# Edge stage: GpSimd's program unrolled, scatters and gathers alternating, indices read in place

### Which function is being tuned?

```python
hs = xs @ w_in2f_s / sqrt(B)                       # node messages, 128 values a node (1 + 3 times 32)
hv = einsum('nbc,bf->nfc', xv, w_in2f_v) / sqrt(B)
s, v = hs[idx_j], hv[idx_j]                        # the gather, one row of 512 bytes an edge
h   = softplus(f_ij @ W1 + b1) - LOG2
Wij = (h @ W2 + b2) * rcut_ij[:, None]             # the filters
edge = concatenate([t_s1 * Wf0, t_s2 * Wf1, t_v1 * Wf2, t_v2 * Wf3, ...])
agg = segment_sum(edge, idx_i, num_segments=n)     # the scatter-add, one row of 1024 bytes an edge
...
x = x + L1_gnn(relu(layernorm(x)))                 # two attention layers, each: project q, k, v;
                                                   # softmax over edges; aggregate; feed-forward
```

### What does the change do?

The two small index tiles and the copies into them go; gathers and scatters read their index column from the arrays `T.dst_ext` and `T.scat_i`, which stay in SBUF for the stage. GpSimd's loop over pairs of groups becomes straight-line code of all 20 groups. Within a group, scatter j of group g is followed by gather j of group g + 2; all waits for `summed_ready` and `msg_free` stand at the start of the group. Before, the order was four gathers of group g + 1, then four scatters of group g.

```diff
-    gather_i = sb("gather_i", [PARTS, 2, GROUP], I32)
-    scatter_i = sb("scatter_i", [PARTS, 2, GROUP], I32)
...
         def _(pool):
-            pooled = chip.sem("pool_done")
             pool.sem_inc(s["summed_free"], 2)
 
-            def gather(g, b):
+            def gather(g, j):
+                tile = g * GROUP + j
+                nc.gpsimd.indirect_dma_start(out=msg[:, g % 2, j], out_offset=None, in_=T.messages[:, :],
+                                             in_offset=bass.IndirectOffsetOnAxis(ap=T.dst_ext[:, tile + 1:tile + 2], axis=0),
+                                             bounds_check=N - 1).then_inc(msg_in[g % 2], 16)
+
+            def scatter(g, j):
+                tile = g * GROUP + j
+                if tile >= 2:
+                    pool.wait_ge(added[j % 2], tile // 2 * 16)
+                    pool.sem_inc(seen, 1)
+                if j == 1 and g > 0:
+                    pool.sem_inc(s["summed_free"], 1)
+                nc.gpsimd.indirect_dma_start(out=T.agg_l0[j % 2][:, :],
+                                             out_offset=bass.IndirectOffsetOnAxis(ap=T.scat_i[:, tile:tile + 1], axis=0),
+                                             in_=summed[:, g % 2, j], in_offset=None, bounds_check=N + PARTS - 1,
+                                             compute_op=ALU.add).then_inc(added[j % 2], 16)
+
+            for g in range(2):
                 pool.wait_ge(s["msg_free"], 1)
                 pool.sem_inc(s["msg_free"], -1)
-                nc.gpsimd.tensor_copy(gather_i[:, b], T.dst_ext[:, ds(g * GROUP + 1, GROUP)]).then_inc(pooled, 1)
...
+                    gather(g, j)
+            for g in range(GROUPS):
                 pool.wait_ge(s["summed_ready"], 1)
                 pool.sem_inc(s["summed_ready"], -1)
+                if g + 2 < GROUPS:
+                    pool.wait_ge(s["msg_free"], 1)
+                    pool.sem_inc(s["msg_free"], -1)
                 for j in range(GROUP):
...
-            gather(0, 0)
-            gather(1, 1)
-            scatter(0, 0, True)
-            with pool.Fori(0, GROUPS // 2 - 1) as i:
-                for k, b in enumerate((1, 0)):
-                    gather(i * 2 + k + 2, 1 - b)
-                    scatter(i * 2 + k + 1, b, False)
-            scatter(GROUPS - 1, 1, False)
+                    scatter(g, j)
+                    if g + 2 < GROUPS:
+                        gather(g + 2, j)
             for b in range(2):
                 pool.wait_ge(added[b], GROUPS * 32)
```

More of the change, by code:

```diff
@@ L714, in gather @@
+            for g in range(2):
                 pool.wait_ge(s["msg_free"], 1)
                 pool.sem_inc(s["msg_free"], -1)
-                nc.gpsimd.tensor_copy(gather_i[:, b], T.dst_ext[:, ds(g * GROUP + 1, GROUP)]).then_inc(pooled, 1)
-                pool.wait_ge(pooled, 1)
-                pool.sem_inc(pooled, -1)
                 for j in range(GROUP):
-                    nc.gpsimd.indirect_dma_start(out=msg[:, b, j], out_offset=None, in_=T.messages[:, :],
-                                                 in_offset=bass.IndirectOffsetOnAxis(ap=gather_i[:, b, j:j + 1], axis=0),
-                                                 bounds_check=N - 1).then_inc(msg_in[b], 16)
@@ L730, in scatter @@
                 for j in range(GROUP):
[L732 to L740, removed]
```

### What does the profiler show before the change?

The page is one execution under the profiler, slowest core; times in us unless marked ns, Lnnn a source line. Parts: engine busy times, 40 slices in busy tenths (PEclk is TensorE's granted clock), DMA queues, the critical chain, the costliest instruction groups (busy, mean ns, idle before and its releaser), DMA issues. The chain is left out here.

```text
span 4274.9 us, 59926 instructions
## 1 busy us (share of the span) xinstructions
PE 3037.6 (71%) x13010; PEld 2366.9 (55%) x13010; DVE 2071.2 (48%) x3710; ACT 1382.6 (32%) x1997; POOL 1759.4 (41%) x1485
## 2 busy tenths in 40 slices
PE   4973321555767989788499649798978849964933
PEld 3961211444556767666378545676766637854532
DVE  2542221654552222255566488442225565648877
ACT  2542320005763434333233102343433323310255
POOL 1336646371110024477378306001447737830621
PEclk9995555557778999899799859899989979985965
DMA  5754442006752222377344456222237744445567
GB/s 173 219 162 87 88 115 37 0 2 192 215 169 75 91 86 92 108 219 215 116 122 130 121 142 182 85 91 87 91 106 215 219 123 122 130 122 143 176 188 218
DMA packets 330470, 563.65 MB, mean 132 GB/s; under 512 B 166761, under 2 KB 178414, under 8 KB 312636
## 3 DMA queue, kind: packets, MB, share of 16 engines
q1 hardware_dynamic: 144338, 397.10, 30.8%
q0 software_dynamic: 186048, 165.69, 16.4%
HBM read 294.08 MB, written 282.70 MB: 135 GB/s over the span
## 5 line engine op out<-in xcount | busy, mean ns | idle before, releaser
L1624 PE MATMUL psP<-w_high,x_high 128*125 128x512 f32 x1920 | 777.9, 405 | 196.6 <-PEq L1620 195.4
L1624 PE MATMUL psP<-w_high,x_low 128*125 128x512 f32 x1920 | 765.8, 399 | 0.0
L1624 PE MATMUL psP<-w_low,x_high 128*125 128x512 f32 x1920 | 763.6, 398 | 0.0
L1576 DVE TENSOR_TENSOR x_low<-xT,x_high 128x1000 fp32r<-128x1000 f32 (+1 forms) x320 | 300.6, 940 | 735.8 <-DVEq L1574 735.8
L1624 PEld LDWEIGHTS psP<-w_high,x_high 128*125 128x125 f32 x1920 | 360.4, 188 | 342.3 <-issue 257.6
L1534 ACT ACTIVATE row<-psP 125x512 f32<-125x512 f32 x480 | 287.8, 600 | 802.8 <-ACTq L1533 802.8
L1568 POOL TENSOR_TENSOR row<-row,bias_row 125x512 f32<-125x512 f32 x160 | 206.5, 1291 | 783.7 <-POOLq L1567 783.7
L1624 PEld LDWEIGHTS psP<-w_high,x_low 128*125 128x125 f32 x1920 | 360.1, 188 | 93.2
L1624 PEld LDWEIGHTS psP<-w_low,x_high 128*125 128x125 f32 x1920 | 361.3, 188 | 85.5
L1524 ACT ACTIVATE x_high<-xT 128x1000 fp32r (+3 forms) x320 | 266.0, 833 | 165.2 <-ACTq L1519 137.8
L1816 POOL DMA_INDIRECT v_rows<-v,src_i x160 | 211.9, 1324 | 173.3 <-issue 163.5
(11 more groups left out here) (287 smaller groups left out, 5557.6 us busy)
## 6 DMA issues: line engine op xcount, KB each, us to landing
k<-row SPq DMA_DIRECT2D x160, 224.0 KB
q<-row SPq DMA_DIRECT2D x160, 224.0 KB
v<-row SPq DMA_DIRECT2D x160, 224.0 KB
attn_rows<-agg SPq DMA_DIRECT2D x40, 896.0 KB
x_rows<-x_rows SPq DMA_DIRECT2D x80, 448.0 KB
agg_l<-xT SPq DMA_DIRECT2D x40, 448.0 KB
agg<-xT SPq DMA_DIRECT2D x20, 896.0 KB
xin_d<-in_x SPq DMA_DIRECT2D x40, 448.0 KB
```

Source lines behind the costliest of these rows:

```text
L1576: nc.vector.tensor_tensor(x_low[:, b], xs, x_high[:, b], ALU.subtract).then_inc(s["split_ready"], 1)
L1624: last = nc.tensor.matmul(psP[k % 4][0:PARTS], x[:, b, c, j * PARTS:(j + 1) * PARTS], w[:, c], start=n == 0, stop=n == len(parts) - 1)
```

### How long did it take before?

| | before |
|---|---|
| time, median of 3 runs | 4272.48 us |
| the profiled execution, its own time | 4276.68 us |
| its span in the trace | 4274.9 us |
| mean granted TensorE clock | 0.827 of full speed |
| busy: TensorE / VectorE / ScalarE / GpSimd | 71% / 48% / 32% / 41% |
| stretch 300 to 745 us (edge stage): busy TensorE / VectorE / ScalarE / GpSimd | 139.75 / 105.61 / 108.14 / 265.95 us of 445 |
| same stretch: DMA engines' busy share, granted TensorE clock | 0.41, 0.53 |

### What was expected?

GpSimd was taken to bound the edge stage, 20.41 us per group of four tiles falling to 15.7: 4.7 us over 18 groups, 85 us, taken as 84, giving 4188 us; range 4172 to 4222 us in 8 cases of 10.

### Faster or slower?

Faster: a run takes 0.96% less time than it did.

| | before | after |
|---|---|---|
| time, median | 4269.81 us of 4 runs (4266.44 to 4273.11) | 4226.35 us of 4 runs (4221.54 to 4241.71) |
| the profiled execution, its own time; its span | 4276.68; 4274.9 us | 4241.71; 4240.0 us |
| first to last scatter starts | 310.6 to 741.2 us | 309.5 to 702.3 us |
| first load of the stage that reads the sums | 962.9 us | 924.5 us |

The ratio of after to before is 0.9904, 95% interval 0.9877 to 0.9932: about 41 us faster (43 between the medians), half of the 84 us forecast. In the profiled execution the edge stage is shorter by 37.8 us (702.3 - 309.5 against 741.2 - 310.6).

A forecast was written before the change was run, and what follows sets the result against it.

The forecast's parts named there:

- The copies cost about 1.8 us per group of four tiles: GpSimd, edge stage: index copies and their semaphores ahead of a group's first gather and first scatter, about 1.8 us, go.
- the 4.7 us a group: Edge stage: saving forecast for each of the 18 groups with gathers, 20.41 us falling to 15.7; 85 us together.
- The wait for the landing: GpSimd's third scatter waits 2.29 us for the first's landing; alternating gathers put the two 7.8 us apart, 0.8 us spare.
- the 6.99 us between scatters into the same table: Edge stage before: start to start from a group's first scatter to its third, which waits for the first one's landing.
- The other engines keep up with 15.7 us: Edge stage: chain from last gather over VectorE to ScalarE's evacuation takes 12.8 us, leaving 3 us of the 15.7 us period.
- The strongest way to the other side: Gathers between scatters delay landings: two scatters of one table need 11 us, period 22 us, about 4301 us; slower at 0.03.
- The unrolled program may wait for its instructions: GpSimd's straight-line code may cost some instruction fetch; with the first and last groups, 85 us saved was taken as 84.

### Why was the prediction right in direction and wrong in size?

The direction and the bound were right: GpSimd set the pace of the edge stage before and still does. The size was not: 84 us were forecast, about 41 came (ratio 0.9904), and 4226.35 us lie 4 us above the stated range, 4172 to 4222 us.

The main cause is that the edge stage also writes 1 MB of zeros per group to DRAM, for a later stage, and that these writes hold up the landing of scatters that are in flight; the forecast put them at nothing. In the changed kernel landings, counted from a scatter's issue, take up to 11.9 us in the steady part, where 6.7 us was the longest before; 14 scatters wait 52 us in all, one for each write of that stretch. With these writes moved to the next stage and nothing else changed, no landing in the steady part takes over 6.8 us, and the kernel takes 4184.43 us, 0.9782 of the kernel before.

- *The copies cost about 1.8 us per group of four tiles.* Right in kind, a little small: with the copies and the loop out and the old order kept, an undisturbed group takes 17.94 us against 20.22 us with them, 2.3 us. The two waits that the forecast names, 1.8 us here and 2.0 us for the landing, add up to 3.8 of the 4.7 us a group that it counts on; the total was sound all the same, as 20.22 us fall to 15.64 where no write disturbs a group. The kernel without copies and loop, in the old order, measured 0.9946 of the time before, about 23 of the 41 us. Part of its gain too was lost to the writes, which fell on scatters again once the period was shorter.
- *The wait for the landing, 2.3 us per group, is covered by the gathers, with 0.8 us to spare.* This is the step that failed: it took the 6.99 us between scatters into the same table for what a landing always needs. They were measured where the writes fell on the gathers; in the kernel before one was issued at 494.37 us, amid the gathers from 491.48 to 497.6 us and ahead of the scatter at 499.15 us. That is why this landing looked constant. With scatters issued every 3.9 us the writes always meet one: two scatters of one table were then 9.7 to 13.2 us apart instead of 7.8, and 0.8 us don't cover landings of up to 11.9 us. While the writes went on, a group took 19.04 us in the new order and 19.10 us in the old one without copies: the alternation brought nothing there. It shows where the writes are over, as 15.64 us per group against the 17.94 us of an undisturbed group in the old order. In the traces it is worth 14 us up to the first load of the stage that reads the sums (924.5 against 938.4 us), nearly all of it in the first group and behind the start of group 14, where the writes end.
- *The other engines keep up with 15.7 us.* Right: from group 1 on no first scatter of a group waited for their data while gathers went on, and with the writes moved 13 groups in a row took 15.87 us each.
- *The strongest way to the other side: gathers between scatters hold up the landings.* The symptom was right, later landings; the source was not. With the writes moved, the gathers stand in the same places and landings take 6.2 us (median; 6.8 at most).
- *The unrolled program may wait for its instructions.* No such wait was seen: the same straight-line program shows 0.30 us ahead of scatter after scatter once the writes are moved.

Without the writes the forecast nearly holds: with them moved in both kernels the change is worth 0.9782 / 0.9970 = 0.981, some 80 us (77 between the medians, 4261.73 and 4184.43 us), where 84 were forecast.

The Trainium skill ("DMA: Bandwidth & Descriptors", section "Issuing engines are not separate DMA queues") says that DMAs started by SyncE, ScalarE or GpSimd run on the same 16 DMA engines and interleave. By that rule SyncE's writes and GpSimd's scatters can get in each other's way, and the traces agree: 6.8 us for the longest landing without the writes, 11.9 us with them. Whether the 16 engines or the memory behind them held the scatters up, and how the engines divide their time between the two, was not measured.

### What carries over to other kernels?

A latency read from a trace belongs to what else ran at that moment; before a wait is called covered, look at which transfers of other queues the new order will put beside it. Here the row to look at was SyncE's, not GpSimd's. Bulk writes that nobody needs soon belong in a stage whose DMA engines are idle: 20 MB of zeros cost some 50 us beside the scatters of the changed kernel, 13 to 16 us beside those of the kernel before, and nothing measurable in the sorting stage, where the DMA engines had been busy for 0.06 of the time.

### What did the runs show of the hardware?

A burst of 1 MB issued on SyncE's queue made an indirect scatter of 125 rows of 1 KB land up to 11.9 us after its issue instead of 6.2. In all five kernels one scatter also waited 33 to 40 us while a broadcast load of 4.9 MB was under way; no run took that load away, so that it is the cause is likely but not shown. A scatter's issue on GpSimd took 2.0 us and a gather's 1.3 us in either order, and alternating them changed neither.
